# Send buffers of the routing stage cut from three to two, and its group loops rolled up

## The chip, the cores and the metric

One NeuronCore of one Trainium2 chip runs the kernel. The metric is the device time of one execution in microseconds (us), lower is better.

## The reference: one graph layer, then eight experts

```python
# x: 12500 rows of 256; 212,500 edge weights with (row, column) places in a 256 x 256 table W
xn = layernorm(x); x = x + xn @ W                       # graph layer
z  = layernorm(x)
xn = layernorm(z) * gamma + beta                        # inside the expert layer
logits = xn @ Wr + br; top 2 of 8 experts, softmax over the two
y = sum over the two: w_e * (gelu(xn @ W1[e] + b1[e]) @ W2[e] + b2[e])   # 256 -> 512 -> 256
out = x + y
```

## The kernel before, in words

The kernel has three stages.

**Tables (0 to about 95 us).** The table W is built, and W1 and W2 are each split into a high and a low part.

**Routing (about 87 to 391 us).** The 98 row tiles of 128 rows go through in 14 groups of 7 (`GROUPS`, `G`; a group's tiles are worked in four pairs, `PAIRS`). Each engine has its own program for a group, and all are written out 14 times in Python. For group g:
- ScalarE normalises the rows (`x_norm`, L1244). TensorE transposes them (L651) and multiplies by W (`edge_product`, L663). VectorE adds x (`add`, L1053) into `x1g`, of which there is one buffer.
- ScalarE normalises `x1g` into the send buffer `zg[b]` (`z_norm`, L1248). This is written in ScalarE's group g+1. TensorE transposes it and forms the router's logits (L675).
- VectorE picks two experts (`route`, L954 to L995), in its group g+1, interleaved with the square roots of other rows. TensorE counts ranks (L683, L684) in its group g+2, and VectorE makes the target row numbers `pos[b]` (`place`, L1003 to L1026) at the head of its group g+2. That releases the semaphore `routed`.
- GpSimd (POOL) then sends group g from `zg[b]` to the table `slots` in HBM: `send`, 14 indirect DMAs (L558), 7 tiles times 2 experts. Each counts on the semaphore `sent[b]`.

Before `z_norm` of a group overwrites `zg[b]`, ScalarE waits on `sent[b]` for the last group that used that buffer. With `RZ = 3` this is the group three before: group g's `z_norm` waits for the send of group g-3. VectorE's `add` of group g+1 overwrites `x1g`, and so waits for `z_norm` of group g (`z_ready`). SyncE stores `x1g` and loads later rows (`turn_over`) when `add` is done.

VectorE orders its own dependent steps by semaphores too: the helper `Steps` waits for `start + n`, where `start` is a multiple of the group's number. In the written-out form this is a constant.

**Experts (about 393 us to the end).** When all sends have landed (SyncE waits on every `sent[b]`), 105 blocks of 256 rows are read back from `slots`, multiplied and added to `out`. Here every engine runs a hardware loop (`Fori`) of four blocks a pass, whose waits take values from registers. This stage is not edited.

Of the kernel before, what the change touches and what calls it, by code (L numbers as in the profile page):

```python
# [5 lines left out]
F32 = mybir.dt.float32  # L6
# [3 lines left out]
U32 = mybir.dt.uint32  # L10
# [39 lines left out]
MB = 4  # L50
YB = 4
UN = 4
RZ = 3
TAIL = UN + NPAIR % UN


# [51 lines left out]
def build(nc, x, src, dst, edge_weight, gamma, beta, Wr, br, W1, b1, W2, b2, out):  # L108
    ctx = ExitStack()
    with ctx:  # L110
        def sb(name, shape, dt):
            return ctx.enter_context(nc.sbuf_tensor(name, shape, dt))

        def sem(name):
            return ctx.enter_context(nc.semaphore(name))
# [71 lines left out]
        esum = sb("esum", [P, G], F32)  # L187
        wtop = sb("wtop", [P, G], F32)
        wsec = sb("wsec", [P, G], F32)
        pos = [sb(f"pos{i}", [P, 2, G], U32) for i in range(RZ)]  # L190

        cnt = sb("cnt", [P, E], F32)
        cnt_i = sb("cnt_i", [P, E], I32)
# [18 lines left out]
        def front(name, shape, dt):  # L212
            return front_ctx.enter_context(nc.sbuf_tensor(name, shape, dt))
# [3 lines left out]
        b1row = front("b1row", [E, H], F32)  # L217
        XG = G * D
        arena_x = front("arena_x", [P, 3 * XG], F32)
        arena_z = front("arena_z", [P, RZ * G * ROW], F32)  # L220
        stage_more = front("stage_more", [P, H], F32)
        xg = [arena_x[:, b * XG:(b + 1) * XG].rearrange("p (s d) -> p s d", s=G) for b in range(2)]
        xn = arena_x[:, 2 * XG:3 * XG].rearrange("p (s d) -> p s d", s=G)
# [9 lines left out]
        ECT = EBLK * EROWS  # L233
        place_raw = arena_z[0:EROWS, 0:ECOLS].bitcast(I32)
        diag_key = arena_z[:, 5 * H:5 * H + PICK * P].rearrange("p (j n) -> p j n", j=PICK)
        zg = [arena_z[:, b * G * ROW:(b + 1) * G * ROW].rearrange("p (s d) -> p s d", s=G) for b in range(RZ)]
        arena_s = front("arena_s", [P, 2 * ECT], F32)
        score = arena_s[:, 0:ECT]
        junk = arena_s[:, ECT:2 * ECT]
# [81 lines left out]
        chosen_ready = sem("chosen_ready")  # L321
        rank_ready = sem("rank_ready")
        routed = sem("routed")
        sent = [sem(f"sent{i}") for i in range(RZ)]

        count_mm = sem("count_mm")
        count_step = sem("count_step")
# [29 lines left out]
        def _(sp):  # L357
# [69 lines left out]
            sp.wait_ge(bias_out, 16)  # L427
            with nc.allow_non_contiguous_dma(reason="a column for each expert and block"):
                sp.dma_start(b1T[:, :], b1_dram.rearrange("e (k p) -> p (e k)", p=P)).then_inc(b1_in, 16)
            for g in range(2, GROUPS - 3):  # L430
                turn_over(g, g % 2)
            turn_over(GROUPS - 3, 1, full=False)
            turn_over(GROUPS - 2, 0, load=False)
            lo, hi = PARTS[1]
# [15 lines left out]
                for h in range(2):  # L450
                    sp.wait_ge(x_in[b][h], 16 * GROUPS // 2 + 16 * (b + h == 2))
            sp.wait_ge(filled, 16 * (E + 2))
            for b in range(RZ):
                sp.wait_ge(sent[b], 16 * 2 * G * len(range(b, GROUPS, RZ)))

            def pair_row(i, u):
                return sp.value_load(tile_i[0:1, 1, bass.ds(UN * i + u, 1)], min_val=0, max_val=SLOTS - PAIR)
# [26 lines left out]
        def _(pool):  # L484
# [68 lines left out]
            def send(g, b, full=True):  # L553
                wait_apart(pool, routed, g + 1, pool_passed)
                for s in range(G):
                    n = P if full or s < G - 1 else LAST
                    for k in range(2):
                        pool.indirect_dma_start(slots[:, :], bass.IndirectOffsetOnAxis(ap=pos[b][0:n, k, s:s + 1], axis=0),  # L558
                                                zg[b][0:n, s, :], None).then_inc(sent[b], 16)
            for g in range(GROUPS):  # L560
                send(g, g % RZ, full=(g < GROUPS - 1))


            def scatter_add(i, u):
# [29 lines left out]
        def _(pe):  # L594
# [72 lines left out]
            def turn_z(g, q, b):  # L667
                pe.wait_ge(z_ready, G * g + PAIRS[q][1])
                turn(PAIRS[q], zg[b], bank[4 + q % 2]).then_inc(zT_mm, 1)
# [17 lines left out]
            def group(g, b, x_side=True, z_side=True, older=True):  # L687

                if x_side:
                    turn_x(g, 0)  # L690
                    turn_x(g, 1)
                    edge_product(g, 0)
                    turn_x(g, 2)
                    turn_x(g, 3)
                if older:
                    ranks(g - 2)
                if x_side:
                    edge_product(g, 1)
                if z_side:
                    turn_z(g - 1, 0, (g - 1) % RZ)  # L700
                    turn_z(g - 1, 1, (g - 1) % RZ)
                    logits(g - 1, 0)
                for q in range(2, NP):
                    if x_side:
                        edge_product(g, q)
                    if z_side:
                        turn_z(g - 1, q, (g - 1) % RZ)
                        logits(g - 1, q - 1)
                if z_side:
                    logits(g - 1, NP - 1)  # L710

            group(0, 0, z_side=False, older=False)
            group(1, 1, older=False)
            for g in range(2, GROUPS):
                group(g, g % 2)
            group(GROUPS, 0, x_side=False)
            ranks(GROUPS - 1)
            pe.wait_ge(routed, GROUPS)
# [66 lines left out]
        def _(dve):  # L785
# [243 lines left out]
            def group(g, b, first=False, last=False, loads=1):  # L1029

                t = Steps(dve, stats_step, STATS_STEPS * g)
                scales = iter(()) if last else x_scales(g + 1, 1 - b, loads)
                router = iter(()) if first else route(g - 1, (g - 1) % RZ)
                places = iter(()) if g < 2 else place(g - 2, (g - 2) % RZ)

                def fill(steps):
                    next(steps, None)

                if not first:
                    for _ in range(4):  # L1040
                        fill(scales)
                for _ in places:
                    fill(scales)

                def add(q):
                    lo, hi = PAIRS[q]
                    if not first:
                        for h, part in enumerate(PARTS):
                            if lo == part[0]:
                                dve.wait_ge(x1_out[h], 16 * g)  # L1050
                        dve.wait_ge(z_ready, G * (g - 1) + hi)
                    dve.wait_ge(g_ready, NP * g + q + 1)
                    v.tensor_tensor(x1g[:, lo:hi, :], bank[2 + q % 2][:, 0:(hi - lo) * D].rearrange("p (s d) -> p s d", d=D),  # L1053
                                    xg[b][:, lo:hi, :], ALU.add).then_inc(g_added, 1)

                def stats(q):
                    dve.wait_ge(g_added, NP * g + q + 1)
                    for s in range(*PAIRS[q]):
                        t.did(v.bn_stats(bn6[:, 0, s, :], x1g[:, s, :]))
                        for _ in range(6 if q < 2 else 2):  # L1060
                            fill(scales)
                add(0)
                add(1)
                for q in range(2, NP):
                    stats(q - 2)
                    add(q)
                for q in range(NP - 2, NP):
                    stats(q)
                fill(scales)
                t.wait(apart=dve_passed)  # L1070
                for s in range(G):
                    t.did(v.bn_aggr(mv[:, 0, s, :], bn6[:, 0, s, :]))
                fill(scales)
                fill(router)
                t.wait()

                t.did(v.tensor_scalar(var_u[:, 0, :], mv[:, 0, :, 1], 1.0 + EPS, EPS * EPS, ALU.mult, ALU.add))
                fill(scales)
                fill(router)
                for _ in rsqrt(t, 0):  # L1080
                    fill(scales)
                    fill(router)
                t.wait()
                shifts(0, z_scale_ready)
                for _ in scales:
                    pass
                for _ in router:
                    pass
                assert t.n == STATS_STEPS, t.n

            group(0, 0, first=True)
            group(1, 1)
            for g in range(2, GROUPS - 2):
                group(g, g % 2)
            group(GROUPS - 2, 0, loads=2)
            group(GROUPS - 1, 1, last=True)
            for _ in place(GROUPS - 2, (GROUPS - 2) % RZ):
                pass
            for _ in route(GROUPS - 1, (GROUPS - 1) % RZ, full=False):
                pass  # L1100
            for _ in place(GROUPS - 1, (GROUPS - 1) % RZ):
                pass


# [99 lines left out]
        def _(act):  # L1204
# [63 lines left out]
            def group(g, b, x_side=True, z_side=True, older=True):  # L1268

                if x_side:  # L1270
                    act.wait_ge(x_scale_ready, g + 1)
                    for s in range(3):
                        x_norm(g, s, b)
                    x_copy(g, 0)
                    x_norm(g, 3, b)
                    x_norm(g, 4, b)
                    x_copy(g, 1)
                    x_norm(g, 5, b)
                    x_norm(g, 6, b)
                    x_copy(g, 2)  # L1280
                if older:
                    exp_gap(g - 2)
                if z_side:
                    act.wait_ge(z_scale_ready, g)
                    wait_from(act, sent[(g - 1) % RZ], 16 * 2 * G * ((g - 1) // RZ))
                    for s in range(4):
                        z_norm(g - 1, s, (g - 1) % RZ)
                    z_copy(g - 1, 0)
                if x_side:
                    x_copy(g, 3)  # L1290
                if z_side:
                    z_norm(g - 1, 4, (g - 1) % RZ)
                    z_norm(g - 1, 5, (g - 1) % RZ)
                    z_copy(g - 1, 1)
                    z_norm(g - 1, 6, (g - 1) % RZ)
                    z_copy(g - 1, 2)
                    z_copy(g - 1, 3)

# [3 lines left out]
            high2(HALF, E // 2)  # L1302
            act.wait_ge(w_low, 2 * PIECES)
            group(1, 1, older=False)
            for g in range(2, GROUPS):
                group(g, g % 2)
            group(GROUPS, 0, x_side=False)
            exp_gap(GROUPS - 1)

# [82 lines left out]
```

## Time and profile before

| | before |
|---|---|
| median of 3 runs | 1067.55 us (1066.31 to 1068.04) |
| the profiled execution's own time | 1067.55 us |
| its span, first to last instruction | 1065.8 us |
| TensorE, VectorE, ScalarE, POOL busy | 902.6, 753.5, 633.5, 630.5 us |
| first and last send of the routing stage (L558) | start at 139.6 and 389.8 us |
| first read of the expert stage (`zin`) issued | 393.15 us |

The profiled execution has the median's time, 1.75 us above its span. Busy shares over the whole span mix the stages: TensorE bounds the expert stage, while the routing stage has to be read by itself.

### The profile page before, as it was taken

How to read it: one execution, taken by the hardware profiler on the slowest of the kernel's cores; microseconds unless marked ns; L12 is line 12 of the kernel's file. 1: busy time of each engine (PE TensorE's matmuls, PEld its weight loads, DVE VectorE, ACT ScalarE, POOL GpSimd, SP SyncE). 2: the span in 40 equal slices, each digit the busy share in tenths (PEclk: the TensorE clock that was granted, in tenths of full speed). 3: DMA queues.
4: the chain of work that ended last, by engine and by line, in shares of the span. 5: the costliest groups of instructions: out<-in, count | busy, mean ns of one | idle time of the engine just before them, and what ended most of it. 6: DMA issues, size and time to landing. Idle time of an engine off the chain costs nothing. (4 is left out here: it accounts for less than half of the span.)

```text
span 1065.8 us, 25585 instructions
## 1 busy us (share of the span) xinstructions
PE 902.6 (85%) x6756; PEld 842.6 (79%) x6757; DVE 753.5 (71%) x2311; ACT 633.5 (59%) x1324; POOL 630.5 (59%) x490
## 2 busy tenths in 40 slices
PE   1494698898986109999999999999999999999991
PEld 1123577777765109999999999999999999999991
DVE  4995798999984606777777777777777777777761
ACT  2244567666654006667667667667677677677661
POOL 3645057777777752465655655655756565656653
PEclk9797798989986559999999999999999999999996
DMA  4144457757654443465554554554654554555542
GB/s 123 56 127 150 135 161 228 225 195 243 210 168 158 148 162 72 73 99 87 82 95 73 93 94 80 82 96 73 93 92 79 83 95 79 92 85 81 93 67 30
DMA packets 95923, 121.47 MB, mean 114 GB/s; under 512 B 15198, under 2 KB 73734, under 8 KB 95752
## 3 DMA queue, kind: packets, MB, share of 16 engines
q0 software_dynamic: 39904, 53.56, 29.1%
q1 hardware_dynamic: 55976, 67.43, 21.9%
q8 instruction: 16, 0.26, 0.1%
q14 instruction: 27, 0.22, 0.1%
HBM read 51.94 MB, written 69.00 MB: 113 GB/s over the span
## 5 line engine op out<-in xcount | busy, mean ns | idle before, releaser
L574 POOL DMA_INDIRECT out_dram<-ysb,yid x210 | 382.6, 1822 | 283.6 <-ACT ysb L1342 132.9
L744 PE MATMUL psum<-xh,w1s 128*128 128x256 f32 x1680 | 310.9, 285 | 0.0
L744 PEld LDWEIGHTS psum<-xh,w1s 128*128 128x128 f32 x1680 | 257.1, 189 | 0.0
L558 POOL DMA_INDIRECT slots<-arena_z,pos x196 | 191.8, 978 | 89.8 <-issue 58.8
L757 PE MATMUL psum<-w2h,hl 128*128 x840 | 237.5, 283 | 0.0
L757 PE MATMUL psum<-w2l,hh 128*128 x840 | 237.3, 283 | 0.0
L757 PE MATMUL psum<-w2h,hh 128*128 x840 | 237.2, 282 | 0.0
L744 PE MATMUL psum<-xl,w1s 128*128 128x256 f32 x840 | 235.3, 280 | 0.0
L1159 DVE TENSOR_TENSOR hl<-hact,hh 128x512 fp32r<-128x512 f32 x210 | 145.6, 693 | 88.0 <-ACT hh L1206 87.8
L1206 ACT ACTIVATE xh<-psum 128x512 fp32r<-128x512 f32 x105 | 62.7, 597 | 221.3 <-PE psum L731 221.3
L1325 ACT ACTIVATE hact<-psum,b1T 128x256 f32<-128x256 f32 x420 | 174.5, 466 | 14.2 <-PE psum L744 2.8
L757 PEld LDWEIGHTS psum<-w2l,hh 128*128 128x128 f32 x840 | 160.4, 191 | 0.0
L757 PEld LDWEIGHTS psum<-w2h,hl 128*128 128x128 f32 x840 | 160.4, 191 | 0.0
L757 PEld LDWEIGHTS psum<-w2h,hh 128*128 128x128 f32 x840 | 160.0, 191 | 0.0
L744 PEld LDWEIGHTS psum<-xl,w1s 128*128 128x128 f32 x840 | 158.1, 188 | 0.0
L1206 ACT ACTIVATE hh<-hact 128x512 fp32r<-128x512 f32 x210 | 132.7, 632 | 6.7
L1153 DVE CAST w1s<-w 128x2048 fp32r x105 | 128.9, 1228 | 0.6 <-issue 0.6
L1148 DVE TENSOR_TENSOR xl<-psum,xh 128x512 fp32r<-128x512 f32 x105 | 72.6, 691 | 64.5 <-ACT xh L1206 63.3
L663 PE MATMUL psum<-table,arena_s 128*128 128x256 f32 x392 | 114.0, 440 | 1.1 <-DVE arena_s L1053 1.1
L1165 DVE TENSOR_TENSOR ysum<-psum,b2all 128x512 f32<-128x512 f32 x105 | 72.6, 691 | 58.7 <-PE psum L757 58.6
L731 PE MATMUL psum<-ident,zin 128*128 128x128 f32 x420 | 63.9, 275 | 42.3 <-DMA zin<-slots 42.3
L1342 ACT ACTIVATE ysb<-ysum,ywt 128x256 f32<-128x256 f32 x210 | 94.3, 499 | 6.3 <-DVE ysum L1165 6.3
(186 smaller groups left out, 1123.8 us busy)
## 6 DMA issues: line engine op xcount, KB each, us to landing
zin<-slots SPq DMA_DIRECT2D x105, 260.0 KB
arena_x<-in_x_dram SPq DMA_DIRECT2D x14, 512.0 KB, 5.4
out_dram<-arena_s SPq DMA_DIRECT2D x14, 512.0 KB
arena_z<-in_L_ffn_W_dram SPq DMA_DIRECT2D x24, 256.0 KB, 2.8
arena_x<-in_x_dram SPq DMA_DIRECT2D x13, 384.0 KB
out_dram<-arena_s SPq DMA_DIRECT2D x13, 384.0 KB
out_dram<-ysb,yid POOLq DMA_INDIRECT x210, 4.3
slots<-arena_z,pos POOLq DMA_INDIRECT x196
```

Of the source, the lines that this page charges most:

```text
L558: pool.indirect_dma_start(slots[:, :], bass.IndirectOffsetOnAxis(ap=pos[b][0:n, k, s:s + 1], axis=0), zg[b][0:n, s, :], None).then_inc(sen ...
L574: pool.indirect_dma_start(out[:, :], bass.IndirectOffsetOnAxis(ap=yid[u % MB][:, n:n + 1], axis=0), ysb[u % YB][:, n, :], None, compute_op ...
L663: last = nc.tensor.matmul(bank[2 + q % 2][:, a * D:(a + 1) * D], xT[q % 2][:, a * D + k * P:a * D + (k + 1) * P], table[:, k, :], start=(k ...
L744: last = nc.tensor.matmul(bank[2 + 2 * b + q][:, m * PAIR:(m + 1) * PAIR], w1s[b][:, w, k, hb * P:(hb + 1) * P], xs[b][:, k * PAIR:(k + 1) ...
L757: last = nc.tensor.matmul(bank[6 + b][:, n * D:(n + 1) * D], hs[:, k * PAIR + n * P:k * PAIR + (n + 1) * P], ws[:, bass.ds(e, 1), k, :].re ...
L1148: v.tensor_tensor(xl[b][:, :], bank[b], xh[b][:, :].bitcast(F32), ALU.subtract).then_inc(xl_ready, 1)
L1153: v.tensor_copy(w1s[b][:, :, :, :].rearrange("p w k h -> p (w k h)"), w1[:, bass.ds(e, 1), :, :, :].rearrange("p a w k h -> p (a w k h)")) ...
L1159: v.tensor_tensor(hl[b][:, half], hact[q][:, :], hh[b][:, half].bitcast(F32), ALU.subtract).then_inc(hl_ready, 1)
L1165: v.tensor_tensor(ysum[b][:, :].rearrange("p (n d) -> p n d", n=2), bank[6 + b].rearrange("p (n d) -> p n d", n=2), b2all[:, bass.ds(e, 1) ...
L1206: return nc.scalar.activation(out_, in_, ACT.Copy)
L1325: ins = nc.scalar.activation(hact[q][:, m * PAIR:(m + 1) * PAIR], bank[2 + 2 * b + q][:, m * PAIR:(m + 1) * PAIR], ACT.Gelu, bias=b1T[:, b ...
L1342: nc.scalar.activation(ysb[u % YB][:, n, :], ysum[b][:, n * D:(n + 1) * D], ACT.Copy, scale=ywt[u % MB][:, n:n + 1]).then_inc(y_ready, 1)
```

## The change

The send buffers `zg` and `pos` go from three to two, so that `z_norm` of group g waits for the send of group g-2. The written-out groups of all five engines become hardware loops of two groups a pass: groups 2 to 11 on VectorE, 2 to 13 on TensorE, 4 to 13 on ScalarE, 0 to 11 on POOL, 2 to 9 on SyncE. The waits inside the loops thereby compare with register values.

```diff
-RZ = 3
-        arena_z = front("arena_z", [P, RZ * G * ROW], F32)
+        arena_z = front("arena_z", [P, 2 * G * ROW], F32)
-        zg = [arena_z[:, b * G * ROW:(b + 1) * G * ROW].rearrange("p (s d) -> p s d", s=G) for b in range(RZ)]
+        zg = [arena_z[:, b * G * ROW:(b + 1) * G * ROW].rearrange("p (s d) -> p s d", s=G) for b in range(2)]
-        sent = [sem(f"sent{i}") for i in range(RZ)]
+        sent = [sem(f"sent{i}") for i in range(2)]
...
-            for g in range(GROUPS):
-                send(g, g % RZ, full=(g < GROUPS - 1))
+            with pool.Fori(0, GROUPS // 2 - 1) as i:
+                for u in range(2):
+                    send(2 * i + u, u)
+            send(GROUPS - 2, 0)
+            send(GROUPS - 1, 1, full=False)
...
-                    wait_from(act, sent[(g - 1) % RZ], 16 * 2 * G * ((g - 1) // RZ))
+                    wait_from(act, sent[1 - b], 16 * G * (g - 1 - (1 - b)))
...
-            for g in range(2, GROUPS - 2):
-                group(g, g % 2)
+            with dve.Fori(1, GROUPS // 2 - 1) as i:
+                for u in range(2):
+                    group(2 * i + u, u)
```

TensorE (`pe.Fori(1, GROUPS // 2)`), ScalarE (groups 2 and 3 written out, then `act.Fori(2, GROUPS // 2)`) and SyncE (`sp.Fori(1, GROUPS // 2 - 2)`) are rolled up in the same way, and every `(g - 1) % RZ` becomes `1 - b`.

## Rows read from the trace of the kernel before

**Rows 1.** The page's DMA queues, one of instructions: packets, MB, share.
```profile
q14 instruction: 27, 0.22, 0.1%
```

**Rows 2.** Windows of the span: busy us (instructions) of each engine, granted clock, DMA share.
```profile
200.00:220.00 20.00, 18.24 (x109) 15.57 (x107) 18.66 (x106) 13.59 (x30) 15.16 (x16) 0.91 0.62 197
...
320.00:340.00 20.00, 11.19 (x56) 9.74 (x56) 11.00 (x60) 6.78 (x15) 15.13 (x17) 0.65 0.51 174
...
360.00:380.00 20.00, 0.00 (x0) 0.00 (x0) 7.96 (x23) 0.00 (x0) 15.44 (x16) 0.50 0.58 202
...
480.00:1066.00 586.00, 564.50 (x4786) 564.29 (x4785) 404.43 (x825) 388.31 (x828) 344.70 (x189) 0.98 0.51 83
```

**Rows 3.** The sends, line L558: durations, first and last start, idle time before them.
```profile
L558 POOL DMA_INDIRECT slots<-arena_z,pos x196: 927/971/2337, 139.6 to 389.8; - x196
  issue: 58.8, 193
  ACT arena_z L1248: 6.6, 4
```

**Rows 4.** Timeline of POOL: starts of single sends (start, duration, idle before).
```profile
139.58 1.01 POOL L558 DMA_INDIRECT slots<-arena_z,pos  x1 [30.40 <-DVE pos L1026]
...
156.23 0.97 POOL L558 DMA_INDIRECT slots<-arena_z,pos  x1 [0.30 <-issue]
...
299.19 0.97 POOL L558 DMA_INDIRECT slots<-arena_z,pos  x1 [0.30 <-issue]
...
317.05 0.97 POOL L558 DMA_INDIRECT slots<-arena_z,pos  x1 [0.30 <-issue]
...
334.89 0.97 POOL L558 DMA_INDIRECT slots<-arena_z,pos  x1 [0.30 <-issue]
...
389.78 0.93 POOL L558 DMA_INDIRECT slots<-arena_z,pos  x1 [0.30 <-issue]
```

**Rows 5.** Timeline of ScalarE: first normalisations of groups 7, 11, 12 and 13.
```profile
235.20 2.06 ACT L1248 ACTIVATE arena_z<-arena_s,shift,rs 128x256 f32<-128x256 f32 x4
...
301.76 2.08 ACT L1248 ACTIVATE arena_z<-arena_s,shift,rs 128x256 f32<-128x256 f32 x4 [1.27 <-DMA slots<-arena_z,pos]
...
320.58 2.08 ACT L1248 ACTIVATE arena_z<-arena_s,shift,rs 128x256 f32<-128x256 f32 x4 [2.39 <-DMA slots<-arena_z,pos]
...
339.19 2.07 ACT L1248 ACTIVATE arena_z<-arena_s,shift,rs 128x256 f32<-128x256 f32 x4 [2.16 <-DMA slots<-arena_z,pos]
```

**Rows 6.** Timeline of VectorE: last row numbers of groups 0, 7, 11, 12 and 13.
```profile
138.48 0.19 DVE L1026 TENSOR_REDUCE pos<-tmp8b 128x7 uint32<-128x56 f32 x1
...
252.86 0.19 DVE L1026 TENSOR_REDUCE pos<-tmp8b 128x7 uint32<-128x56 f32 x1
...
319.46 0.21 DVE L1026 TENSOR_REDUCE pos<-tmp8b 128x7 uint32<-128x56 f32 x1
...
339.50 0.21 DVE L1026 TENSOR_REDUCE pos<-tmp8b 128x7 uint32<-128x56 f32 x1
...
355.39 0.21 DVE L1026 TENSOR_REDUCE pos<-tmp8b 128x7 uint32<-128x56 f32 x1
```

**Rows 7.** Timeline of VectorE: first and last of group 11's 28 interleaved steps.
```profile
313.30 0.18 DVE L954 TENSOR_TENSOR lg<-psum,lbias 128x56 f32<-128x56 f32 x1
...
316.86 0.29 DVE L988 TENSOR_TENSOR_SCAN earlier<-running,chosen 128x64 bf16<-128x64 bf16 x1
```

**Rows 8.** Timeline of VectorE: two dependent steps alone; after a skipped loop; a loop's return.
```profile
310.33 0.17 DVE L833 TENSOR_TENSOR rs_a<-rs 128x7 f32<-128x7 f32 x1
310.54 0.17 DVE L836 SCALAR_TENSOR_TENSOR rs_a<-rs_a,var_u 128x7 f32<-128x7 f32 x1
...
86.82 0.06 DVE L944 MEMSET gap<- 128x7 f32 x1 [3.24 <-issue]
...
601.99 0.69 DVE L1148 TENSOR_TENSOR xl<-psum,xh 128x512 fp32r<-128x512 f32 x1 [0.52 <-ACT xh L1206]
```

**Rows 9.** Timeline of SyncE's queue: the fillers written to the table.
```profile
366.24 9.10 SPq L447 DMA_DIRECT2D slots<-filler  x8
```

More of the change, by code:

```diff
@@ L189, in build @@
         wsec = sb("wsec", [P, G], F32)
-        pos = [sb(f"pos{i}", [P, 2, G], U32) for i in range(RZ)]
+        pos = [sb(f"pos{i}", [P, 2, G], U32) for i in range(2)]
         cnt = sb("cnt", [P, E], F32)
@@ L429, in _ @@
                 sp.dma_start(b1T[:, :], b1_dram.rearrange("e (k p) -> p (e k)", p=P)).then_inc(b1_in, 16)
-            for g in range(2, GROUPS - 3):
-                turn_over(g, g % 2)
+            with sp.Fori(1, GROUPS // 2 - 2) as i:
+                for u in range(2):
+                    turn_over(2 * i + u, u)
+            turn_over(GROUPS - 4, 0)
             turn_over(GROUPS - 3, 1, full=False)
@@ L452, in _ @@
             sp.wait_ge(filled, 16 * (E + 2))
-            for b in range(RZ):
-                sp.wait_ge(sent[b], 16 * 2 * G * len(range(b, GROUPS, RZ)))
+            for b in range(2):
+                sp.wait_ge(sent[b], 16 * 2 * G * GROUPS // 2)
             def pair_row(i, u):
@@ L699, in group @@
                 if z_side:
-                    turn_z(g - 1, 0, (g - 1) % RZ)
-                    turn_z(g - 1, 1, (g - 1) % RZ)
+                    turn_z(g - 1, 0, 1 - b)
+                    turn_z(g - 1, 1, 1 - b)
                     logits(g - 1, 0)
@@ L706, in group @@
                     if z_side:
-                        turn_z(g - 1, q, (g - 1) % RZ)
+                        turn_z(g - 1, q, 1 - b)
                         logits(g - 1, q - 1)
@@ L713, in _ @@
             group(1, 1, older=False)
-            for g in range(2, GROUPS):
-                group(g, g % 2)
+            with pe.Fori(1, GROUPS // 2) as i:
+                for u in range(2):
+                    group(2 * i + u, u)
             group(GROUPS, 0, x_side=False)
@@ L1032, in group @@
                 scales = iter(()) if last else x_scales(g + 1, 1 - b, loads)
-                router = iter(()) if first else route(g - 1, (g - 1) % RZ)
-                places = iter(()) if g < 2 else place(g - 2, (g - 2) % RZ)
+                router = iter(()) if first else route(g - 1, 1 - b)
+                places = iter(()) if first or (isinstance(g, int) and g < 2) else place(g - 2, b)
                 def fill(steps):
@@ L1092, in _ @@
             group(1, 1)
-            for g in range(2, GROUPS - 2):
-                group(g, g % 2)
+            with dve.Fori(1, GROUPS // 2 - 1) as i:
+                for u in range(2):
+                    group(2 * i + u, u)
             group(GROUPS - 2, 0, loads=2)
             group(GROUPS - 1, 1, last=True)
-            for _ in place(GROUPS - 2, (GROUPS - 2) % RZ):
+            for _ in place(GROUPS - 2, 0):
                 pass
-            for _ in route(GROUPS - 1, (GROUPS - 1) % RZ, full=False):
+            for _ in route(GROUPS - 1, 1, full=False):
                 pass
-            for _ in place(GROUPS - 1, (GROUPS - 1) % RZ):
+            for _ in place(GROUPS - 1, 1):
                 pass
@@ L1284, in group @@
                     act.wait_ge(z_scale_ready, g)
-                    wait_from(act, sent[(g - 1) % RZ], 16 * 2 * G * ((g - 1) // RZ))
+                    wait_from(act, sent[1 - b], 16 * G * (g - 1 - (1 - b)))
                     for s in range(4):
-                        z_norm(g - 1, s, (g - 1) % RZ)
+                        z_norm(g - 1, s, 1 - b)
                     z_copy(g - 1, 0)
@@ L1291, in group @@
                 if z_side:
-                    z_norm(g - 1, 4, (g - 1) % RZ)
-                    z_norm(g - 1, 5, (g - 1) % RZ)
+                    z_norm(g - 1, 4, 1 - b)
+                    z_norm(g - 1, 5, 1 - b)
                     z_copy(g - 1, 1)
-                    z_norm(g - 1, 6, (g - 1) % RZ)
+                    z_norm(g - 1, 6, 1 - b)
                     z_copy(g - 1, 2)
@@ L1304, in _ @@
             group(1, 1, older=False)
-            for g in range(2, GROUPS):
-                group(g, g % 2)
+            group(2, 0)
+            group(3, 1)
+            with act.Fori(2, GROUPS // 2) as i:
+                for u in range(2):
+                    group(2 * i + u, u)
             group(GROUPS, 0, x_side=False)
```

## The prediction, made before the changed kernel was run

> **What bounds the kernel now.** I read the windows first, to see which engine is busy in which stage. In the routing stage VectorE is busy for 18.66 us of 20 and POOL for 15.16 of 20, and one would take VectorE for the bound [rows 2]. But from 360 us on VectorE has almost nothing left and TensorE nothing at all, while POOL goes on as before (15.44 of 20). Then come POOL's own lines. The 196 sends start between 139.6 and 389.8 us, and for 193 of them the only idle time is 0.30 us of issue each, 58.8 us together [rows 3]. So POOL sends without a break: (389.8 - 139.6) / 195 = 1.28 us a send, 17.9 us a group of 14. The front (normalise, route, place) is faster: the last row numbers of group 7 are out at 253.0, those of group 13 at 355.6 [rows 6], which is 17.1 us a group with its slow last ones; the normalisations of groups 7 and 11 begin at 235.20 and 301.76, 16.6 us a group [rows 5]. The front is ahead, POOL is the bound, and the send of group 13 starts about 18 us after its row numbers are ready.
>
> Its end sets the start of the expert stage: the last send ends at 389.78 + 0.93 = 390.71 us [rows 4], the first read of `slots` is issued at 393.15. Nothing in the expert stage is edited. Whatever the last send loses or gains, the kernel does.
>
> The third thing to read is ScalarE's wait for the send buffers: 6.6 us in only 4 waits [rows 3], the last groups', when POOL has fallen furthest behind [rows 5]. With three buffers that wait is nearly free.
>
> **The change, part by part.**
>
> *Two buffers instead of three.* `z_norm` of group g now waits for the landing of send g-2. This closes a ring: send g-2 ends, its data land, group g is normalised, routed and placed, send g starts and runs. One turn of the ring covers two groups. It has five terms:
>
> 1. Landing and the wait's release, from the end of the last send to `z_norm`. Group 11 waited for send 8, whose last piece ended at 299.19 + 0.97 = 300.16, and began at 301.76: 1.6 us. Group 12: 318.02 to 320.58, 2.6 us. Group 13: 335.86 to 339.19, 3.3 us [rows 4, 5]. Taken: 2.3, bounds 1.6 and 3.3.
> 2. First `z_norm` to the last row number. Group 7: 235.20 to 253.05, 17.9 us. Group 11: 301.76 to 319.67, 17.9. Group 12: 320.58 to 339.71, 19.1. Group 13, with no further rows to work beside it: 339.19 to 355.60, 16.4 [rows 5, 6]. Group 11 was held for 1.27 us, group 12 for 2.39 us, and in group 12's window the granted clock was 0.65 (1 would be 2.4 GHz throughout, 0.5 the lower level of 1.2) where 0.91 stood earlier, with TensorE busy for 11.19 us of 20 [rows 2, 5]. In the changed kernel the even groups are held for about 7 us (below), so TensorE pauses and I expect stretches at the lower of its two clocks. I take 19.0, the row of a held group, with bounds 17.9 and 21.
> 3. What register values add in those loops. Every wait in them, some 66 a group on VectorE, now compares with a value made anew, where constants stood. The trace doesn't show VectorE doing this among steps as short as these. Lower bound: nothing, if the value is made while an earlier step runs. Upper: the 28 interleaved steps of routing and square roots take 313.30 to 316.86, or 0.13 us each [rows 7], because one chain fills the other's gaps; steps that get no such filling start 0.21 us apart [rows 8]. 28 x 0.08 = 2.2 us, plus something at the hand-overs to ScalarE and TensorE, estimated at 0.8: 3.0. I take 1.7, a little over the middle, since the short steps follow each other so closely that little is left to hide behind. The loop's return itself showed 0.52 us idle on VectorE in the expert stage, with a load of table entries and a wait on ScalarE in it [rows 8]. I put it inside the 1.7.
> 4. Row numbers to the first send: 138.67 to 139.58, 0.9 us [rows 4, 6].
> 5. The 14 sends: 13 starts of 1.275 us and 0.97 for the last (139.58 to 156.23 + 0.97 = 157.20 for group 0): 17.6 us [rows 4].
>
> Sum: 2.3 + 19.0 + 1.7 + 0.9 + 17.6 = 41.5 us for two groups. POOL alone needs 2 x 17.9 = 35.9. So the ring is now the bound, with 5.6 us of POOL standing idle in every two groups.
>
> Where the turns begin: sends 0 and 1 need no wait, so send 0 still ends at 157.20. Even groups hang on it: send 12 ends six turns later, at 157.2 + 6 x 41.5 = 406.2, and send 13 follows at 424.1. (The odd ring turns just as fast; send 1 ends 17.9 us after send 0, and an odd group's row numbers come when POOL is just finishing the even one, so the idle time falls ahead of the even sends.) Against 390.7 that is +33.4 us. The hold of an even group: the buffer comes 41.5 - 17.9 = 23.6 us after the odd one's did, the front would be back in 16.6, so about 7 us. Who is queued behind the waiting ScalarE: the copies of transposed rows and the next group's `x_norm`; TensorE waits for these, VectorE's `add` waits for `z_norm` because there is one `x1g`, SyncE's stores and loads wait for `add`. All of them have slack by the same 7 us, and none of it can be worked ahead past that `add`; so this hold isn't won back.
>
> *After the last send.* The tables and fillers must be out as well: now the last filler is issued at 375.3 us, 19.7 after the last row numbers [rows 6, 9], with 15 us to spare. In the new order group 13's row numbers come some 3 us before send 12 ends, so they are ready about when send 13 ends. Cost taken as nothing; if they were late it would be 1 to 2 us.
>
> *Loops on POOL and SyncE.* POOL's 14 sends in a group have the same fixed operands, and only the wait for `routed` takes a register value: within term 4. SyncE isn't near the path (its `turn_over` follows `add`). Nothing.
>
> Time: 1067.55 (the profiled execution, which is the median) + 33.4 = 1101 us.
>
> **The rivals.**
>
> *Forecast, ring with its terms as above:* own range from the bounds. Low: 1.6 + 17.9 + 0 + 0.9 + 17.6 = 38.0, so 6 x (38.0 - 35.9) = +13, 1080 us. High: 3.3 + 21 + 3.0 + 0.9 + 17.6 = 45.8, +59, 1127 us. Not all ends fall together: 1084 to 1120.
>
> *Instruction supply at the loop's return.* VectorE's new loop has two groups of over 86 steps each, besides the register work. The largest loop it runs today has 825 steps in some 24 passes, 34 a pass [rows 2]; so no row shows so large a loop returning on VectorE. TensorE's (4786 matmuls in 24 passes, 200 a pass, and as many loads) returns without trouble, and its new one is smaller. The one row that shows a far jump on VectorE, past a skipped loop, has 3.24 us of idle with nothing to wait for [rows 8]. The return falls right between an even group's routing and its placing, on the ring. Five such returns or exits would add 5 x 3.24 = 16 us: 1117 us. Against it: nothing says that the 3.24 us was code loading, and instruction packets are few [rows 1]. The Trainium skill, page "Runtime: NRT & Kernel Launch", section "Instruction fetch mechanics", says that a taken branch to code outside the window held by the engine forces a fetch before work goes on, and holds kernels to be better off unrolled; this rule speaks against the change, and by it the time is this rival's 1117 us.
>
> *VectorE becomes the bound.* If each of the 66 waits a group costs the 0.08 us of term 3 with nothing to hide behind, that is 5.3 us a group, 16.6 + 5.3 = 21.9 us a group, two groups 43.8 against the ring's 41.5. +2.3 a turn, 6 x 2.3 = +14 on the forecast, about 1115 us. Against it: much of a group's VectorE time is in longer steps, such as the 0.69 us of a 128x512 add [rows 8], under which register work hides.
>
> *The change does nothing to the time.* POOL stays the bound if the ring turns within 35.9, so if term 2 with term 3 is at most 35.9 - 2.3 - 0.9 - 17.6 = 15.1 us. The shortest in the rows, with no other rows beside it, is 16.4. Time 1067.5 to 1069.
>
> *Faster.* Only a quicker send could do it, say if the 0.30 us of issue between sends [rows 3] vanished in a loop. At 0.97 us a send POOL would need 27.2 us for two groups. But the ring would then still take 2.3 + 19.0 + 1.7 + 0.9 + 13.6 = 37.5: slower than now by 6 x 1.6 = 10 us. It turns to a gain only below (35.9 - 23.9) / 14 = 0.86 us a send, less than any send took [rows 3]; at 0.8 it would be 6 x 0.8 = 5 us, 1063 us. The expert stage isn't edited and offers nothing.
>
> **How the numbers follow.** Ring as forecast 0.74, instruction supply 0.12, VectorE bound 0.08, no change 0.04, faster 0.02. The first three are all slower by far more than 0.2%, which is about what a measurement of this kernel can tell; of the fourth half may be over it. That gives slower 0.95, same 0.03, faster 0.02. The predicted time is the ring's, 1101 us. The range takes the ring's low bound, 1080, and at the top the two costlier rivals at 1117 and 1115 with some of the ring's own spread on them, 1128.
>
> **What the changed profile would show.** Sends no longer in one run: gaps of 5 to 6 us on POOL ahead of even groups 2, 4, ... 12, released by the row numbers (L1026 before), none or nearly none ahead of odd ones. ScalarE's wait on `sent` grows from 6.6 us in 4 waits to about 7 us in each of six even groups and 1 to 2 us in odd ones. Send 12 ends near 406 us, send 13 near 424, and the first read of `slots` follows 2.4 us later; the expert stage keeps its 672 us. From `z_norm` to the last row number an even group takes 19 + 1.7 = 20.7 us. Instruction supply right: idle VectorE of about 3 us with no releaser every two groups, just before the placing. VectorE bound: no idle time on VectorE in the stage, and gaps on POOL ahead of odd groups too.
>
> What would make it wrong: terms 2 and 3, each counted six times, so 1 us more or less in either is 6 us in the result.

## The result and the profile after

The changed kernel takes 1110.31 us (median of 4 runs, 1105.84 to 1112.89) against 1067.8: a ratio of 1.0371, 95% interval 1.0338 to 1.0404. It is slower by 42.5 us in the runs, and by 38.2 us between the two profiled executions (span 1104.0 against 1065.8). A second comparison, below, gave 1105.8 us and 1.0354; the 21 executions of the changed kernel on record with this result run from 1100.0 to 1112.9 us, with a median of 1107.0. The forecast was 1101, between 1080 and 1128.

First the sends after the change (line L559 now): durations, first and last start, idle time before them and who waited for them.

```profile
L559 POOL DMA_INDIRECT slots<-arena_z,pos x196: 923/971/2107, 139.6 to 431.2; - x196
...
  DVE pos L1031: 73.2, 10
  issue: 58.6, 186
...
  ACT arena_z L1254: 36.9, 7
```

Set against [rows 3]: the first send starts at 139.6 us as before, the last at 431.2 instead of 389.8. The 0.30 us of issue is unchanged. New are 73.2 us of waiting for row numbers (30 of them the first wait, as before), and ScalarE's wait for a send buffer grew from 6.6 us in 4 waits to 36.9 us in 7.

One turn of the ring, group 8: the end of send 6, ScalarE's normalisation, VectorE's last row number and POOL's first send. Timelines of POOL, ScalarE and VectorE after.

```profile
288.39 2.08 ACT L1254 ACTIVATE arena_z<-arena_s,shift,rs 128x256 f32<-128x256 f32 x4 [5.69 <-DMA slots<-arena_z,pos]
...
303.54 0.97 POOL L559 DMA_INDIRECT slots<-arena_z,pos  x1 [0.30 <-issue]
...
312.98 0.21 DVE L1031 TENSOR_REDUCE pos<-tmp8b 128x7 uint32<-128x56 f32 x1
...
314.00 0.96 POOL L559 DMA_INDIRECT slots<-arena_z,pos  x1 [9.50 <-DVE pos L1031]
```

ScalarE is held for 5.69 us, begins at 288.39 (send 6 ended at 286.7), the row numbers are out 24.8 us later at 313.19, and POOL has stood idle for 9.50 us since send 7. Before, nothing stood between two sends but 0.30 us [rows 4].

The same stretch on TensorE shows what lies in those 24.8 us:

```profile
289.54 2.10 PE L655 MATMUL psum<-ident,arena_z 128*128 128x128 f32 x8 [5.47 <-ACT arena_z L1254]
291.43 1.78 PE L679 MATMUL psum<-wrg,arena_s 128*128 128x8 f32 x8
293.06 3.76 PE L667 MATMUL psum<-table,arena_s 128*128 128x256 f32 x8
...
310.46 1.76 PE L667 MATMUL psum<-table,arena_s 128*128 128x256 f32 x7
```

Eight passes of L667 take 3.76 us right after TensorE's 5.47 us of idle time; seven take 1.76 at the end of the same group. That is its clock, 1.2 GHz and then 2.4: the granted clock was 0.50 from 289.54 to 306 us and 0.75 from 306 to 312.3, where it was 1.00 before the pause (282 to 288 us). The page's line of granted clock, in tenths for 40 slices of the span, has more low digits in the stage now. Before, then after, with the instruction packets of [rows 1], of which there are fewer:

```profile
PEclk9797798989986559999999999999999999999996
```

```profile
PEclk9797887688687755999999999999999999999996
...
q14 instruction: 18, 0.15, 0.0%
```

The mean over the stage hardly moved (0.79 before, 0.76 after, from 158 to 391 us). What is new is where it is low: in the first 8 us from each even group's `z_norm` it was 0.50 to 0.57, where before it was 1.00 in groups 2 to 10 and 0.63 in group 12, the one that was held.

The ring's terms, as the mean of the six even groups 2 to 12 of this profile, beside the forecast:

| term | forecast | measured |
|---|---|---|
| 1. end of send to `z_norm` | 2.3 | 1.6 (1.5 to 1.7) |
| 2 and 3. `z_norm` to the last row number | 20.7 | 22.4 (18.3 to 24.8) |
| 4. row numbers to the first send | 0.9 | 0.8 |
| 5. fourteen sends | 17.6 | 17.9 (one of the six took 19.5) |
| one turn | 41.5 | 42.7 |

Send 0 ends at 157.2, send 12 at 413.3 (forecast 406.2), send 13 at 432.2 (forecast 424.1). That is +41.5 us against 390.7. From the last send to the first read of the table it is 3.6 us instead of 2.4, since the fillers now come out late, as the SyncE queue after shows; they were 15 us early [rows 9].

```profile
422.86 9.23 SPq L448 DMA_DIRECT2D slots<-filler  x8
435.75 1.52 SPq L461 DMA_DIRECT2D zin<-slots  x2
```

And the expert stage, which isn't edited, is 4.4 us shorter: from the first read to the end 668.3 us instead of 672.7. Together 41.5 + 1.1 - 4.4 = 38.2, the difference of the spans. This 4.4 us nobody had forecast. The window from 500 to 1000 us, TensorE busy without a pause in both kernels at the full granted clock, counts more matmuls after the change. Before, then after:

```profile
500.00:1000.00 500.00, 500.00 (x4242) 500.00 (x4241) 360.60 (x736) 343.46 (x733) 301.35 (x164) 1.00 0.52 86
```

```profile
500.00:1000.00 500.00, 500.00 (x4274) 500.00 (x4273) 362.30 (x742) 347.15 (x741) 305.90 (x166) 1.00 0.54 87
```

### The profile page after: what moved, and what is told of

Its sections match the earlier page's. It is cut to its first block and busy times, and to the rows that moved or that the text cites. A ratio compares the mean times of both kernels' runs of the same rounds, so it can differ in the third digit from the quotient of the medians.

```text
span 1104.0 us, 26409 instructions
## 1 busy us (share of the span) xinstructions
PE 927.8 (84%) x6756; PEld 861.9 (78%) x6757; DVE 755.8 (68%) x2311; ACT 635.0 (58%) x1324; POOL 632.7 (57%) x490
## 5 line engine op out<-in xcount | busy, mean ns | idle before, releaser
L559 POOL DMA_INDIRECT slots<-arena_z,pos x196 | 191.2, 976 | 131.7 <-DVE pos L1031 73.2
L762 PE MATMUL psum<-w2l,hh 128*128 x840 | 234.4, 279 | 0.0
L762 PE MATMUL psum<-w2h,hl 128*128 x840 | 234.3, 279 | 0.0
L762 PEld LDWEIGHTS psum<-w2h,hl 128*128 128x128 f32 x840 | 157.8, 188 | 0.0
L762 PEld LDWEIGHTS psum<-w2h,hh 128*128 128x128 f32 x840 | 157.6, 188 | 0.0
L762 PEld LDWEIGHTS psum<-w2l,hh 128*128 128x128 f32 x840 | 157.2, 187 | 0.0
L667 PE MATMUL psum<-table,arena_s 128*128 128x256 f32 x392 | 129.1, 485 | 0.0
L667 PEld LDWEIGHTS psum<-table,arena_s 128*128 128x128 f32 x392 | 92.2, 248 | 14.8
```

The source lines that it names most:

```text
L667: last = nc.tensor.matmul(bank[2 + q % 2][:, a * D:(a + 1) * D], xT[q % 2][:, a * D + k * P:a * D + (k + 1) * P], table[:, k, :], start=(k ...
L762: last = nc.tensor.matmul(bank[6 + b][:, n * D:(n + 1) * D], hs[:, k * PAIR + n * P:k * PAIR + (n + 1) * P], ws[:, bass.ds(e, 1), k, :].re ...
```

## The experiments

Each was compared with the kernel before on the same chip. "Turn" is (end of send 12 - end of send 0) / 6 in the run's profile, "pass" is the time of four blocks in the expert stage.

| kernel | median us | ratio to before (95%) | turn us | pass us |
|---|---|---|---|---|
| before | 1067.7 to 1069.1 | 1 | 36.0 | 24.53 |
| changed | 1110.3 | 1.0371 (1.0338 to 1.0404) | 42.7 | 24.35 |
| changed, again | 1105.8 | 1.0354 (1.0336 to 1.0372) | 43.9 | 24.35 |
| two buffers, no loops | 1105.3 | 1.0348 (1.0308 to 1.0389) | 42.0 | 24.35 |
| the same, again | 1101.5 | 1.0305 (1.0282 to 1.0328) | 42.6 | 24.35 |
| two buffers, 22 extra matmuls | 1098.1 | 1.0264 (1.0233 to 1.0294) | 42.0 | 24.35 |
| two buffers, 13 extra matmuls | 1091.1 | 1.0223 (1.0206 to 1.0240) | 40.2 | 24.35 |
| four buffers, no loops | 1055.7 | 0.9869 (0.9838 to 0.9899) | 36.0 | 24.03 |
| four buffers, rolled | 1055.8 | 0.9877 (0.9846 to 0.9908) | 35.9 | 24.03 |
| changed, buffers moved back | 1113.6 | 1.0431 (1.0402 to 1.0461) | 42.7 | 24.53 |
| before, buffers 64 bytes lower | 1064.3 | 0.9953 (0.9934 to 0.9972) | 36.0 | 24.35 |
| before, 64 bytes higher | 1055.8 | 0.9892 (0.9875 to 0.9908) | 36.0 | 24.03 |
| before, 128 bytes lower | 1070.5 | 1.0021 (1.0004 to 1.0038) | 35.9 | 24.59 |
| before, hidden halves alone higher | 1054.6 | 0.9864 (0.9841 to 0.9886) | 36.0 | 23.97 |

Turn and pass come from one profiled execution each. That of "changed, again" was the longest of its kernel, 1114.6 us, 9 us above the median. Two profiles of the same kernel can differ by 3 us in one group: group 4's way from `z_norm` to the row numbers took 21.3 us with two buffers and no loops, and 24.6 when measured again.

**Two buffers alone.** The written-out kernel with

```diff
-RZ = 3
+RZ = 2
```

> The kernel before with two send buffers instead of three and nothing rolled up: every group stays written out, every wait keeps its constant. Theory A (the ring of two buffers carries the whole loss, loops and register values cost next to nothing): send 12 ends at 409 to 413 us as in the changed kernel (413.3), gaps of about 6 us on POOL ahead of every even group, time within 5 us of the changed kernel's, 1102 to 1112. Theory B (the register values and the loops' returns are what stretched the even groups' way from normalisation to row numbers to 22.4 us): that way falls back to 19 to 20 us, send 12 ends near 395 us, time 1087 to 1092.

1105.3 us, send 12 at 412.1 us. Theory A: the short ring by itself carries nearly all of the loss. And no register value is in this kernel's routing stage, yet its even groups took 21.6 us from `z_norm` to the row numbers on average, 22.3 when measured again, against 22.4 and 23.7 in the two profiles of the changed kernel. So only 0.8 to 1.4 us of that way are left for loops and register values, and the rest, forecast at 19.0, was too small.

**Keeping TensorE's clock up.** Ahead of each even group's transposes TensorE does matmuls whose results aren't used:

```diff
+                    if keep and x_side and isinstance(g, int) and g % 2 == 1 and g > 1:
+                        for _ in range(keep):
+                            nc.tensor.matmul(bank[4][:, 0:D], ident[:, :], table[:, 0, :], start=True, stop=True)
                     turn_z(g - 1, 0, (g - 1) % RZ)
```

with `keep = 22` on top of the kernel of two buffers.

> Two send buffers, nothing rolled up, and TensorE does 22 matmuls of the table (128x256, results not used, in a bank that is free) while it would stand idle ahead of each even group's transposes. Theory A' (the idle time drops TensorE's clock to 1.2 GHz and the even group then runs through TensorE at half speed): the way from normalisation to row numbers falls from about 22 to about 19 us, 3 us in each of six turns, so the time is 15 to 20 us below that of the same kernel without the extra matmuls, 1088 to 1093. Rival (the clock doesn't matter, the way is VectorE's and ScalarE's): no change, or slower by what the extra matmuls hold up.

7 us less in the median than the same kernel without them (1105.3), but only 3 us less than that kernel's second measurement below (1101.5), from which the intervals don't separate it. The turn is 42.0 us as without. So it is not the 15 to 20 us expected, and inconclusive. The profile says why. TensorE's timeline, group 8:

```profile
282.27 9.66 PE L704 MATMUL psum<-table,ident 128*128 128x256 f32 x44
291.77 1.04 PE L653 MATMUL psum<-ident,arena_z 128*128 128x128 f32 x8
293.05 1.06 PE L677 MATMUL psum<-wrg,arena_s 128*128 128x8 f32 x8 [0.25 <-ACT arena_s L1211]
293.97 1.97 PE L665 MATMUL psum<-table,arena_s 128*128 128x256 f32 x8
```

The clock stayed up: the logits' passes take 1.06 us where the changed kernel had 1.78, eight passes of the product 1.97 where it had 3.76. But the 44 passes of the extra matmuls take 9.66 us, from 282.27 to 291.9, and run on after ScalarE has its buffer and begins (286.68 us here), so the transposes come late.

With 13 of them:

> Two send buffers, nothing rolled up, and 13 extra matmuls (128x256) ahead of each even group's transposes instead of 22. The 22 kept TensorE's clock up (1.0 GHz share 0.92 over the stage instead of 0.79) but ran 9.66 us where only 7 us stood idle, so the transposes started 3 to 4 us late and the gain was eaten. 13 of them take 5.7 us and fit. Clock theory: the even groups' way from normalisation to row numbers falls from 21.6 to 18 to 19 us, send 12 ends at about 395 us, time 1080 to 1090. Rival (the clock doesn't set that way): still 21 to 22 us, send 12 at about 410 us, time 1098 or more.

(The 0.92 and 0.79 there are mean granted clocks from 158 to 391 us; the levels are 1.2 and 2.4 GHz.)

```profile
236.26 5.78 PE L704 MATMUL psum<-table,ident 128*128 128x256 f32 x26
241.87 1.19 PE L653 MATMUL psum<-ident,arena_z 128*128 128x128 f32 x8
243.15 1.06 PE L677 MATMUL psum<-wrg,arena_s 128*128 128x8 f32 x8
244.07 1.97 PE L665 MATMUL psum<-table,arena_s 128*128 128x256 f32 x8
```

1091.1 us, 10 to 14 us below the same kernel without them and 1 us outside what was expected; send 12 ends at 397.6. Groups 2, 6 and 10, where the extra work fits the hold as here, took 17.7, 18.2 and 18.5 us from `z_norm` to the row numbers, against 24.7, 21.1 and 20.7 without. Their holds were nearly as long as there (5.9, 5.2 and 6.8 us against 5.8, 5.6 and 7.1), so it is the way behind the hold that got shorter. The granted clock of the stretch above, 236.26 to 246.1 us, is 1.00. In groups 4 and 8 the buffer came early and the extra work was in the way (23.7 and 22.4 us); the odd groups 3 and 7, now held for 3 us themselves with nothing to fill it, took 22.8 and 22.7 us instead of 18.7 and 19.3. Both eat part of the gain. So the lower clock after each hold is shown to be a part of the ring's length, 2 to 7 us where nothing else interferes. The Trainium skill, page "TensorE: Matmul & The Clock Gate", section "Part 1: The HAM clock gate", says that the clock falls to 1.2 GHz when the engine is idle; the trace agrees, with 3.76 us for eight passes after a hold and 1.97 with the hold filled.

**Loops without a short ring.** Four send buffers, for which the small tile `b1row` moved into one of the send buffers' places (the third one's, not the fourth's as the expectation below says), once written out and once in hardware loops of four groups a pass (two on SyncE):

```diff
-RZ = 3
+RZ = 4
...
+            with pool.Fori(0, GROUPS // 4) as i:
+                for u in range(4):
+                    send(4 * i + u, u)
...
+            with dve.Fori(0, 2) as i:
+                for u in range(4):
+                    group(4 * i + u + 2, u % 2, c=u + 2)
```

> Four send buffers, nothing rolled up (one small tile moved into the fourth buffer's place to make room). If POOL's own 14 sends a group bound the stage, the 6.6 us of waits for a buffer vanish and the time doesn't move: 1064 to 1069. If those waits had cost anything, 2 to 5 us faster.

> Four send buffers and the groups rolled into hardware loops of four groups a pass (two a pass on SyncE), so loops and register values without a short ring. Theory A (loops cost next to nothing): POOL stays the bound, 1064 to 1070, and the front's pace stays at 16.6 to 17 us a group. Rival (instruction supply at a loop's return, 3 us idle on VectorE each time): the front's pace gets worse by 0.8 us a group, still under POOL's 17.9, so the time hardly moves but VectorE shows such an idle stretch. Rival (register values cost VectorE 0.08 us each): the front's pace is 20 us or more a group, the time 1090 or more.

They took 1055.7 and 1055.8 us, 13 us less than before, which no expectation had. Their turn is 36.0 and 35.9 us, POOL's own pace, and the last send ends at 391.9 and 389.6: the routing stage gained nothing. The gain is in the expert stage (24.03 us a pass), and led to the next experiments. For the loops the two say: rolled or not makes no difference when POOL is the bound, though the front is a little slower in loops (the normalisations of groups 7 to 11 start 16.9 us apart instead of 16.4), and far from the 20 us that costly register values would have made. The sends of the rolled one wait for row numbers no more than before, and nobody waits for a buffer:

```profile
L560 POOL DMA_INDIRECT slots<-arena_z,pos x196: 923/971/2341, 138.6 to 388.7; - x196
...
  issue: 58.5, 192
  DVE pos L1033: 31.2, 4
```

It also shows, once, an idle stretch of the kind that the rival of instruction supply forecast. VectorE's timeline at its only loop return, in the kernel rolled by four; then the same place, a return in the changed kernel, rolled by two:

```profile
199.22 0.40 DVE L1002 TENSOR_SCALAR tok<-tok 128x7 f32<-128x7 f32 x1
202.77 1.41 DVE L860 BATCH_NORM_STATS2 bn<-arena_x 128x6 f32<-128x256 f32 x4 [3.15 <-issue]
```

```profile
307.94 0.17 DVE L1000 TENSOR_SCALAR tok<-tok 128x7 f32<-128x7 f32 x1
308.43 1.41 DVE L858 BATCH_NORM_STATS2 bn<-arena_x 128x6 f32<-128x256 f32 x4 [0.31 <-issue]
```

3.15 us without a releaser for the body of four groups (549 instructions a pass in the trace, register work included), 0.31 us for that of two (284), and 0.31 to 0.35 us at all four returns of the changed kernel. Leaving either loop cost nothing (0.02 and 0.01 us). The Trainium skill, page "Runtime: NRT & Kernel Launch", section "Instruction fetch mechanics", says that a branch out of the window held costs a fetch. That fits these two rows, which don't show a fetch itself.

**What the loops cost in the short ring.** Both kernels in one comparison:

> The changed kernel once more, beside the kernel with two buffers and no loops, to measure what the loops and register values alone cost. From the profiles a turn of the ring took 42.7 us with loops and 42.0 without, so 6 x 0.7 = 4 us between the two, 1.040 and 1.036 of the kernel before. Rival (the loops cost nothing and the two profiles differ by chance): the same time within 1 us.

> Two send buffers, everything written out: 4 us below the changed kernel of the same comparison if the loops cost 0.7 us a turn, the same time if they cost nothing.

1105.8 against 1101.5 us; the ratios to before, 1.0354 (1.0336 to 1.0372) and 1.0305 (1.0282 to 1.0328), lie apart. The loops cost 4 to 5 us (the first comparisons' 1110.3 and 1105.3 say the same), which is 0.7 to 0.8 us a turn. The two pairs of profiles have 0.7 and 1.3, the latter with that long execution in it. In both pairs 0.8 us lies between the count of the chosen experts (the scan) and the last row number, where the loop's return falls: 5.3 and 5.5 us on average over the even groups 2 to 10 with loops, 4.5 and 4.8 without. The odd groups, with no return on that way, took no longer in loops (4.6 and 4.7 us against 4.8 and 4.8). VectorE's idle time at the return is 0.3 of the 0.8. What makes up the rest is open.

**The expert stage.** The change also dropped the third `pos` tile. What is allocated later moved down by 64 bytes a partition, the expert stage's buffers among them. The next five kernels change only where tiles lie. In the changed kernel:

```diff
-        pos = [sb(f"pos{i}", [P, 2, G], U32) for i in range(2)]
+        pos = [sb(f"pos{i}", [P, 2, G], U32) for i in range(3)]
```

> The changed kernel with a third, unused row-number tile, which puts the expert stage's buffers back to where the kernel before has them. Address theory: 24.53 us for four blocks of the expert stage instead of 24.35, so 4 to 5 us slower than the changed kernel, 1.043 to 1.046 of the kernel before. Rival (the stage is quicker in the changed kernel because its code is shorter): the same time as the changed kernel.

1113.6 us, a pass of 24.53: the 4 to 5 us are gone again. In the kernel before, the third `pos` tile allocated last; an unused tile of 56 bytes ahead of `cnt`; two `pos` tiles allocated last:

> The kernel before with three send buffers, and only the third row-number tile (56 bytes a partition) allocated last, so that the expert stage's buffers lie 64 bytes lower, where the changed kernel has them. Address theory: four blocks of the expert stage take 24.35 us as in the changed kernel instead of 24.53, 4 to 5 us less in all, time 1062 to 1065. Rival (the shorter code or the loops' place in it made the stage quicker): 24.53 and no change, 1067 to 1069.

> The kernel before with an unused tile of 56 bytes a partition, so that the expert stage's buffers lie 64 bytes higher, where the four-buffer kernel has them. Address theory: 24.03 us for four blocks, 13 us less in all, time 1054 to 1057. Rival (the fourth buffer made the four-buffer kernel 13 us faster): 24.53 and no change.

> The kernel before with two row-number tiles allocated last, so that the expert stage's buffers lie 128 bytes lower (start at a multiple of 256 bytes for the halves of the hidden layer). Address theory has no number for this place yet; the three known ones are 24.53, 24.35 and 24.03 us, and 23.5 to 24.6 is expected here. Rival (addresses don't matter): 24.53.

1064.3, 1055.8 and 1070.5 us: each pass as foretold where there was a number. The last, with the hidden layer's halves `hh` and `hl` at a multiple of 256 bytes, is the slowest place of the four (24.59). The turn stays at 35.9 to 36.0 us in all three, and 42.7 in the one before: where tiles lie changed the expert stage and not the ring. The same window as above, for 64 bytes higher:

```profile
500.00:1000.00 500.00, 500.00 (x4331) 500.00 (x4329) 367.99 (x749) 351.78 (x749) 305.68 (x167) 1.00 0.53 88
```

And only the hidden layer's halves moved:

```diff
+        sb("spare", [P, 14], F32)
         hh = [sb(f"hh{i}", [P, KH * PAIR], F32R) for i in range(2)]
```

> The kernel before with the unused 56 bytes allocated just ahead of the hidden layer's high and low halves, so that only these (and the two output tiles behind them) lie 64 bytes higher, while the staged W1, the inputs and the biases stay. If the address of the halves, the stationary operand of the second product, is what counts: 24.03 us for four blocks and 1054 to 1057. If it is that of the staged W1 or the inputs: 24.53 and 1067 to 1069.

1054.6 us, 23.97 us a pass. So moving the halves `hh` and `hl`, TensorE's stationary operand in the second product, with the output tiles behind them, is enough for the whole gain; the staged W1 and the inputs lay where they lay before. Which of the moved tiles it is, isn't shown. The page's rows of the second product agree; first before, then with everything 64 bytes higher, then with the halves alone:

```profile
L757 PE MATMUL psum<-w2h,hl 128*128 x840 | 237.5, 283 | 0.0
```

```profile
L758 PE MATMUL psum<-w2h,hl 128*128 x840 | 232.5, 277 | 0.0
```

```profile
L758 PE MATMUL psum<-w2h,hl 128*128 x840 | 234.3, 279 | 0.0
```

But the second product isn't all of it. The rows of the first product, in the same order, stay the same with everything higher, and get shorter with the halves alone, though none of its operands had moved:

```profile
L744 PE MATMUL psum<-xh,w1s 128*128 128x256 f32 x1680 | 310.9, 285 | 0.0
```

```profile
L745 PE MATMUL psum<-xh,w1s 128*128 128x256 f32 x1680 | 311.3, 285 | 0.0
```

```profile
L745 PE MATMUL psum<-xh,w1s 128*128 128x256 f32 x1680 | 306.5, 284 | 0.0
```

In that last kernel about a third of the 0.56 us that a pass gained lies in the first product, by the distances between the starts of its matmuls (121.0 ns on average for `xh` instead of 123.2, 115.5 for `xl` instead of 117.2). So an account by the second product's stationary operand alone doesn't cover it, and the mechanism is open.

This kernel, with three buffers, written out and one unused tile, is 1.4% faster than before, as fast as the four-buffer ones within their spread.

## Why the prediction was right, and where a term was off

**POOL was the bound, and the last send sets the end.** Right. The last send is 41.5 us later, and 38.2 us arrive at the end; two further sums, of +1.1 and -4.4, make the difference. That the profiled execution ends only 5 us above the 1101 is in part luck. Terms 2 and 3 were too small by 1.7 us a turn, 10 us in all; against that stood term 1, too long by 4 us in all, and the 4.4 us of the expert stage, which nobody had forecast and which have nothing to do with the ring.

**The ring of two buffers.** Right, and shown by the kernel with two buffers and nothing else (ratio 1.0348) and by the ones with four, in which it is open and the routing stage as long as before. Idle time falls ahead of the even sends as said, 2.9 to 9.5 us of it, 7.0 on average, where 5 to 6 stood in the forecast. ScalarE's holds ahead of even groups came to 4.7 to 7.5 us, 5.6 on average instead of 7; the 1 to 2 us forecast for odd groups weren't there, only group 13 waited, 3.28 us.

**Term 1** was 0.7 us too long: 1.6 instead of 2.3. Why the two landings of 2.6 and 3.3 us that I had averaged in were longer isn't shown.

**Term 2** was 19.0 forecast, and it was this one that was too small. Without any register value the even groups take 21.6 us (22.3 when measured again), above the bound of 21 too. I had named the lower clock after a hold and took a row with a hold of 2.4 us and a granted clock of 0.65 for it. Here, after a hold of 5.69 us, the granted clock was 0.50 for 16 us: eight product passes in 3.76 us, the logits in 1.78 instead of 1.06. With the pause filled the same way takes about 18 us.

**Term 3**, register values, was put at 1.7 us a turn, 10 us in all. Loops and register values together measured 4 to 5 us in all, 0.7 to 0.8 us a turn. But my way of working it out was wrong: the 28 interleaved steps that I priced at up to 2.2 us more took exactly as long as before. VectorE's timeline after has their first at 303.92 and their last at 307.48, 3.56 us apart; [rows 7] have 313.30 and 316.86, also 3.56 us.

```profile
303.92 0.22 DVE L959 TENSOR_TENSOR lg<-psum,lbias 128x56 f32<-128x56 f32 x1 [0.61 <-PE psum L679]
...
307.48 0.29 DVE L993 TENSOR_TENSOR_SCAN earlier<-running,chosen 128x64 bf16<-128x64 bf16 x1
```

Terms 2 and 3 together were 20.7 forecast and 22.4 measured, so the sum was nearer than term 2 alone.

**After the last send**, "1 to 2 us if they were late" applied: 1.1 us.

**The expert stage keeps its 672 us** failed: 668.3. I took "not edited" for "not changed"; a dropped 56-byte tile moved its buffers, and with it put back the stage took 672.7 us again.

**The rivals.** Instruction supply: 0.31 to 0.35 us a return instead of 3.24. In a body twice as large one return cost 3.15 us; that this was instruction supply is likely, not shown. Its condition stood in the prediction (no loop of this size had been seen on VectorE), its price came from a jump over code that had not been run. VectorE as the bound: its `add` waited for `z_norm` for 30.5 us in 12 waits between 158 and 420 us (4.80 us in group 9), and its dense stretch was no longer than before. No change and faster: excluded as reckoned, though a gain was to be had from a place that I had said "offers nothing".

## What to carry to other kernels

A buffer count is a ring: write down what must happen between two uses of one buffer, divide by the uses per turn, and compare with the pace of the engine that is the bound; here 42.7 us for two groups against 36.0. A hold in such a ring costs more than its own length when TensorE pauses in it and comes back at the lower clock. And after removing or adding any tile, compare the stages that weren't edited too: addresses moved, and here that was the only thing tried that made the kernel faster than before.

## What the runs showed of the hardware beyond that

- The rate of float32r matmuls depended on where tiles begin in SBUF. With the second product's stationary tiles (128x128, 256 columns moving) at 64, 128, 192 and 0 bytes above a multiple of 256, a pass of 208 matmuls took 24.35, 24.53, 24.03 and 24.59 us. The other buffers moved along, and only the second product's rows changed between 128 and 192 (283 to 277 ns). With those tiles and the output tiles at 192 and the rest left alone it was 23.97 us, and the first product's rows fell as well (310.9 to 306.5 us). Why isn't shown.
- A return of VectorE's hardware loop cost 0.31 to 0.35 us of idle time with 284 instructions in the body (four returns) and 3.15 us with 549 (one return).
- Waits on register values, made anew at each of 66 waits a group, left VectorE's densest stretch of 28 short steps at 3.56 us.
